# Layer 1 attention: the pair bias of the exponentials' scores as three bf16 parts

### Which function is being tuned?

```python
scores = jnp.einsum('bhqd,bhkd->bhqk', Q, K)
scores = (scores + relative_time) * scale
scores = jnp.where(attn_mask[:, None, :, :], scores, -jnp.inf)
attn = jax.nn.softmax(scores, axis=-1)
attn = jnp.nan_to_num(attn, nan=0.0)
out = jnp.einsum('bhqk,bhkd->bhqd', attn, V)
...
x = x + jnp.tanh(g_xattn[1]) * _L1_xattn_ref(_layernorm(x, axis=-1), ctx_1024, ctx_1024, fside_Bx1xSxS2_0, mask_BxSxS2_bk0, ...)
```

### What does the change do?

The bias for the exponentials' scores is kept as three bf16 tiles whose sum is the fp32 bias: its rounding to bf16, the rounding of what remains, and the rounding of what remains then. GpSimd makes them by three copies with two subtractions between them. TensorE adds each part to both banks by a bf16 matmul with the bf16 identity: six bf16 matmuls in place of two fp32 ones. The bias for the maxima is as before. `pair_biased` is raised by the last of the copies.

```diff
-            self.r_k = [t("bias_kq", [P, P]) for _ in range(2)]
+            self.r_k = [t("bias_kq_parts", [P, 3, P], BF16) for _ in range(2)]
...
         if self.mask:
-            for j in range(2):
-                t.matmul(c.banks[2 + j].rearrange("p (h q) -> p h q", h=4), c.ident,
-                         self.r_k[b % 2][:, None, :].to_broadcast([P, 4, P]), start=True, stop=False, skip_group_check=True)
+            for part in range(3):
+                for j in range(2):
+                    t.matmul(c.banks[2 + j].rearrange("p (h q) -> p h q", h=4), c.identb,
+                             self.r_k[b % 2][:, part, None, :].to_broadcast([P, 4, P]), start=part == 0, stop=False, skip_group_check=True)
...
-        for n, dst in enumerate((self.r_q[i], self.r_k[i])):
+        for n in range(2):
             g.tensor_scalar(self.neg, self.keep[i][n], BIG, -BIG, ALU.mult, ALU.add).then_inc(*c.gstep.up())
             g.tensor_copy(self.kept, self.keep[i][n]).then_inc(*c.gstep.up())
             g.wait_ge(*c.gstep.now())
             g.tensor_tensor(self.rel[i][n], self.rel[i][n], self.kept, ALU.mult).then_inc(*c.gstep.up())
             g.wait_ge(*c.gstep.now())
-            g.tensor_tensor(dst, self.rel[i][n], self.neg, ALU.add).then_inc(*(self.pair_biased if n else c.gstep).up())
             if n == 0:
+                g.tensor_tensor(self.r_q[i], self.rel[i][n], self.neg, ALU.add).then_inc(*c.gstep.up())
                 g.wait_ge(*c.gstep.now())
+        rest = self.rel[i][1]
+        g.tensor_tensor(rest, rest, self.neg, ALU.add).then_inc(*c.gstep.up())
+        for part in range(3):
+            g.wait_ge(*c.gstep.now())
+            g.tensor_copy(self.r_k[i][:, part, :], rest).then_inc(*(self.pair_biased if part == 2 else c.gstep).up())
+            if part < 2:
+                g.wait_ge(*c.gstep.now())
+                g.tensor_tensor(rest, rest, self.r_k[i][:, part, :], ALU.subtract).then_inc(*c.gstep.up())
```

### Where does the old version spend its time?

How to read it: one execution, slowest core, us unless ns; L and a number is a source line. 1 busy time by engine, 2 the same in 40 slices (tenths; PEclk the granted TensorE clock), 3 DMA queues, 4 the chain that set the end, 5 groups by cost and what they waited for, 6 DMA issues and landing times.

```text
span 2681.4 us, 39813 instructions
## 1 busy us (share of the span) xinstructions
PE 2324.8 (87%) x16201; PEld 1717.4 (64%) x16201; DVE 1244.8 (46%) x2480; ACT 675.2 (25%) x1346; POOL 535.9 (20%) x690
## 2 busy tenths in 40 slices
PE   6996799679996999957997999899799999998676
PEld 3565688445556999934662455678566666674665
DVE  3554122244453222225567877677232332333997
ACT  2331112122211111112333433122233323323110
POOL 2112100332223100052112222100000000001886
PEclk9997899789997999977998999999899999998777
DMA  2002778201004289921001111932100000000000
GB/s 83 2 2 85 271 279 290 65 12 35 11 7 163 81 302 335 325 81 40 2 2 47 63 63 69 340 110 94 63 1 1 1 1 1 0 17 0 9 11 14
DMA packets 63853, 226.40 MB, mean 84 GB/s; under 512 B 13733, under 2 KB 38837, under 8 KB 48697
## 3 DMA queue, kind: packets, MB, share of 16 engines
q1 hardware_dynamic: 59064, 211.27, 22.1%
q0 software_dynamic: 4608, 12.59, 1.4%
HBM read 182.39 MB, written 41.43 MB: 83 GB/s over the span
## 4 chain that ended last, share of the span: by engine, by line
PE 75%; DVE 10%; ACT 5%; POOL 5%; issue 4%; DMA 1%; SPq 0%; DVEq 0%; POOLq 0%; ACTq 0%
PE bank L1428 12%; PE bank L1442 6%; PE bank L1974 4%; PE bank L1916 4%; PE bank L1863 4%; PE bank L1023 4%; PE bank L1001 4%; PE bank L1046 4%; PE bank L139 3%; PE bank L979 3%; PE bank L465 3%; PE bank L409 2%; PE bank L1014 2%; PE bank L398 2%; PE bank L522 2%
## 5 line engine op out<-in xcount | busy, mean ns | idle before, releaser
L1428 PE MATMUL bank<-block_T,expert_w 128*128 128x128 f32 (+1 forms) x2352 | 280.1, 278 | 1.6 <-issue 1.6
L1428 PEld LDWEIGHTS bank<-block_T,expert_w 128*128 128x128 f32 (+1 forms) x2352 | 271.3, 189 | 14.3 <-issue 9.3
L152 POOL TENSOR_SCALAR ln_var_eps<-ln_mean_var 128x1 f32<-128x1 f32 x128 | 31.2, 244 | 1237.4 <-DVE ln_mean_var L147 1237.0
L1598 DVE TENSOR_TENSOR hidden<-silu,bank 128x256 f32<-128x256 f32 x202 | 78.7, 389 | 306.2 <-ACT silu L1490 306.2
L1113 ACT ACTIVATE probsT<-bank 128x512 f32<-128x512 f32 x192 | 104.2, 594 | 376.4 <-PE bank L1023 376.4
L1162 DVE TENSOR_REDUCE row_max<-bank 128x4 bf16<-128x512 f32 x192 | 123.5, 685 | 134.7 <-PE bank L1001 134.7
L1490 ACT ACTIVATE silu<-bank 128x256 f32<-128x256 f32 x202 | 72.5, 359 | 416.8 <-PE bank L1428 416.8
L139 PE MATMUL bank<-identity,x_normed 128*128 128x128 f32 x256 | 57.8, 315 | 106.0 <-DVE x_normed L160 77.2
L2361 PE MATMUL bank<-identity,xpert_weight_parts 128*128 128x128 f32 x512 | 95.4, 372 | 59.1 <-POOL xpert_weight_parts L2631 59.1
L1667 POOL DMA_INDIRECT gathered<-sorted_y,pos_int x48 | 47.9, 999 | 491.4 <-DMA sorted_y<-block_out 479.6
L1442 PE MATMUL bank<-expert_w,hidden 128*128 128x256 f32 (+1 forms) x588 | 141.6, 383 | 0.0
(11 more groups left out here) (286 smaller groups left out, 4596.3 us busy)
## 6 DMA issues: line engine op xcount, KB each, us to landing
expert_w<-in_L_experts SPq DMA_DIRECT2D x39, 1536.0 KB, 9.0
expert_w<-in_L_experts SPq DMA_DIRECT2D x23, 2176.0 KB, 8.7
combine_exp_rows<-slot_logits SPq DMA_DIRECT2D x16, 1024.0 KB, 3.8
expert_w<-in_expert_w SPq DMA_DIRECT2D x11, 1024.0 KB, 7.6
dispatch<-combine_exp_rows SPq DMA_DIRECT2D x10, 1024.0 KB, 4.8
block_rows<-sorted_x SPq DMA_DIRECT2D x62, 128.0 KB, 8.6
sorted_y<-block_out SPq DMA_DIRECT2D x62, 128.0 KB, 8.7
slot_logits<-combine_exp_rows SPq DMA_DIRECT2D x6, 1024.0 KB, 5.4
```

The costliest lines, as they stand in the source:

```text
L1428: mm = t.matmul(c.banks[o][0:m, at:at + P], w[:, col:col + m], x_in[:, k, :], start=k == 0, stop=k == KD - 1)
```

### How fast was the old version?

| | |
|---|---|
| time, median of 3 runs | 2674.6 us (2674.44 to 2674.71) |
| profiled execution | 2682.66 us, span 2681.4 us |
| granted TensorE clock over the span | 0.919 |
| busy over the span: PE, PEld, DVE, ACT, POOL | 87%, 64%, 46%, 25%, 20% |
| 540 to 810 us (the units): PE, DVE, ACT, POOL busy | 249.3, 128.4, 65.1, 79.3 us of 270 |
| chain that ended last, by engine | PE 75%, DVE 10%, ACT 5%, POOL 5% |

### What was predicted before the run?

TensorE was taken to bound layer 1's attention, with 249 of 270 us matmul. Saving 13.5 us against 17.5 us of waits gave 4 us slower, the clock 3 us more: 2681 us, range 2673 to 2690.

### Faster or slower?

New time over old: 1.0075, so slower.

| | before | after |
|---|---|---|
| time, median | 2674.65 us (2674.44 to 2674.83, 4 runs) | 2693.58 us (2690.34 to 2700.93, 4 runs) |
| ratio to before | | 1.0075, 95% interval 1.0052 to 1.0097 |
| span of the profiled execution | 2681.4 us | 2689.1 us |
| from the first to the last bias matmul for the exponentials | 553.9 to 803.2: 249.3 us | 559.5 to 822.8: 263.3 us |

The change made the kernel 0.75% slower, 19 us. The two spans differ by less, 7.7 us. Behind layer 1's attention, up to the first matmul of the last stage, the profiled execution of before took 1683.4 us (803.2 to 2486.6) and that of after 1671.4 us (822.8 to 2494.2), although the code there is the same. The profiled execution of before was 8 us above its median, and that of after, with 2690.34 us, was the fastest of its four. So the stage is compared by itself, and the total by the medians.

What follows compares the result with a forecast made beforehand.

Steps and rivals of the forecast that it cites:

- the clock: Layer 1's attention: a third of eight new TensorE gaps cost 1 to 2 us each at lower clock, 3 us more.
- The waits: Layer 1's attention: TensorE waits for GpSimd's longer job, 2.4 us in six tight batches, 1.4 us in two: 17.5 us.
- The saving in matmuls: Layer 1's attention: six bf16 bias matmuls replace four fp32 passes, 0.43 us less in each of 32 units: 13.5 us.
- The strongest way to the other side: GpSimd hides its extra work through short copies or larger slack; the whole 13.5 us is won, 2661 us; faster 0.08.

### Why the prediction missed

The prediction gave 2681 us with 2673 to 2690 us; the kernel took 2693.6 us. It had the direction and the mechanism right, and the size of one term, the clock, far too small.

**The main cause.** TensorE waited for GpSimd's longer job in eight batches, and the granted clock fell behind most of these waits. The waits cost 17.4 us and the lower clock behind them 9.1 us in the traced execution, more than the 15.8 us by which the matmuls of the stage became shorter. The wait was needless: the scores that stood still read only the maxima's bias, ready 3.9 us before the signal (754.46 against 758.35 us in one batch). With that bias announced by itself the same matmuls and the same GpSimd work took 2657.0 us, 0.56% faster than before.

**The clock: 3 us forecast, 9.1 us measured in one trace, up to 16.3 us by the medians. This is the step that failed.** It was put down as a third of the eight new gaps at 1 to 2 us each, on the strength of two old gaps of about 2 us of which one had lowered the clock. In the trace of after the clock fell behind five of the six long waits and behind neither of the short ones. After the wait of 2.28 us that ended at 790.9 us the clock held, and the unit behind it (one loop step of TensorE, from its first bias matmul to the next unit's) took 6.73 us (790.92 to 797.65); after the one that ended at 758.6 us it fell, and the like unit took 8.27 us (758.61 to 766.88), 1.54 us more; the worst took 9.59 us (619.43 to 629.02). The five add up to 9.1 us. With matmuls that compute nothing put into the waits, the clock stayed at 1.00 behind all eight, the stage fell from 263.3 to 252.0 us and the median from 2693.6 to 2677.3 us. Some 2.3 us of the 11.3 us in the stage are other things: 0.8 us of shorter waits, and one fall of the clock behind a wait for ScalarE that the trace with the filled waits does not have.

**The waits: 17.5 us forecast, 17.4 us measured.** In eight batches, those for which the prediction had read the least slack, TensorE stood idle six times for 2.3 to 2.5 us and twice for 1.2 us, 16.7 us in all. The units that end in these waits are 17.4 us longer than the same units of the changed kernel with the maxima's bias announced by its own signal, where TensorE doesn't wait for GpSimd. That the forecast met this so closely is in part luck: GpSimd's job grew by 2.07 us (3.54 to 5.61 us) where 2.2 us were put down, and TensorE's unit shrank by 0.51 us where 0.43 us were, and the two errors cancel. GpSimd is busy 21% of the span and still sets the pace there, because its job starts only after the layer norm of the unit before and the next batch's first scores need its end.

**The saving in matmuls: 13.5 us forecast, 16.3 us measured.** The prediction took the fp32 matmuls' length of 1.98 us, whose end overlaps the next line, and counted three times the 0.52 us of two bf16 ones. From start to start it is 1.83 us against 1.30 us, and like units at the full clock are 0.51 us shorter (6.05 to 5.54 us), 16.3 us over 32 units. With one signal for each bias in both kernels (two signals, as it is called below), the stage of the bf16 parts was 14.2 us shorter (233.1 against 247.3 us) and the time 17.6 us. The Trainium skill, "TensorE: Matmul & The Clock Gate", section "Wait — 56ns, not 53.3ns?", gives 215.7 ns from start to start for 512 columns at 2.4 GHz. The trace agrees: six take 1.30 us. This error went the other way and made the forecast look better than its clock term was.

**The stage in numbers.** It became 14.0 us longer (249.3 to 263.3 us). Its 31 units between the first and the last bias matmul saved 15.8 us, the waits cost 17.4 us, and the clock behind them 9.1 us. Another 3.1 us came from falls of the clock behind two waits of 2.0 us for ScalarE, at 648 and 717 us, where it had held in the trace of before. That is 13.8 us. The 3.1 us cannot be put down to the change: the clock fell behind one of these two waits also in both traces without any wait for GpSimd, at 637 us with the bf16 parts and two signals and at 708 us with the fp32 bias and two signals.

**What stays open.** The medians differ by 18.9 us and the stage by 14.0 us. The trace of before was 8 us above its median, so the fp32 kernel with two signals, traced at 2674.78 us, is the better base: against it the changed kernel's trace is 15.6 us longer, and its stage 16.0 us, so none of the traced loss lies outside the stage. The other 3.2 us are the distance from the traced run, 2690.34 us, to the median. The longer runs had a lower granted clock (0.913 in that of 2700.93 us against 0.917), so more or longer stretches at the lower clock are likely, but where they lay no trace shows. Nor is it shown why about 4 us of the 16.0 us fall into the stage's first five units, before the first wait for GpSimd.

**The strongest way to the other side** was that GpSimd would hide its extra work and the kernel take 2661 us. It did not hide it, but 13.5 us was no overstatement of the saving: with the wait moved the kernel took 2657.0 us.

### What carries over to other kernels?

When work moves from a full engine to an idle one, look not at the idle engine's busy share but at the one signal that its job raises: add the new time to the job, subtract the slack at each hand-over, and split the signal if a first part of the result is enough to go on. Where a change makes TensorE stand still again and again, put a price on the clock behind each new gap: here it fell behind five of six waits of 2.3 to 2.5 us and behind three of six of 1.7 to 1.9 us, for 1.54 us or more each, and in the traced execution that cost half as much as the waits. A gain that turns into a loss by a wait may need only the wait moved: here one more signal turned 0.75% slower into 0.56% faster.

### What did the runs show of the hardware?

Equal waits did not have equal effects. In the changed kernel the waits that ended at 790.9 and 805.5 us were both 2.28 us, with the same matmuls around them; the clock was 1.00 behind the first and 0.82, then 0.75, in the two stretches of 4 us from 804 us on behind the second. Neither of the two waits of 1.2 us lowered it. The same wait could also end differently in two kernels' executions: behind the wait of 2.0 us for ScalarE in the middle of the stage the clock held in the trace of before (at 642 us) and fell with two signals and the bf16 parts (at 637 us). The Trainium skill, "TensorE: Matmul & The Clock Gate", section "What's actually happening", says that the window in which the monitor judges TensorE's activity runs freely and does not start anew with the kernel, so that the moment at which the clock rises varies with where in the window the first matmul lands. The traces fit this, as equal gaps had different outcomes in one execution, but that this is the reason is not shown.

GpSimd's copy of 128x128 from fp32 to bf16 took 0.29 us, as the cast from uint8 to fp32 did, and its subtraction with a bf16 operand 0.43 us, against 0.45 us with fp32 ones alone.
